# A decoder layer with a routed expert stage: first expert group of ten full tiles, second group of 25, combining behind the last tile

### What does this kernel compute?

```python
x = layernorm(x + self_attention(x))
x = layernorm(x + cross_attention(x, context))
# expert layer
logits = xf @ Wg.T + bg                      # xf: 1792 x 512, logits: 1792 x 8
vals, idx = top_k(logits, 2)
w = softmax(vals)
all_out = einsum('nd,ehd->neh', xf, We) + be # only the chosen two are needed
out = sum(take(all_out, idx) * w, axis=1)
x = layernorm(x + out)
```

### What does the change do?

The first group now runs only tiles that are certain to be full: 2240 pairs on 8 experts hold at least ten full tiles, and ten are run. The pairs that do not fit (the rest of each expert's rows, and the experts behind the tenth tile) are carried over and placed together with the second group's pairs, in 25 tiles; 35 in all. The placing of the second group covers 32 columns of pairs in place of 12, sits at tiles 4 to 8 in place of 9 to 15, and has some more links for the carrying. Combining is no longer interleaved: all rows of the tokens stay in a buffer each, and all 16 blocks are combined behind the last scatter, with the loads of the experts' rows issued without a wait between them; for six blocks ScalarE measures mean and variance in place of VectorE. The last output projection, sequence 6's transposes and its logits now precede the first tile's transposes on TensorE, and the loads of experts 6 and 7 are issued at tiles 3 and 6 in place of 0 and 1.

```diff
-MOE_TILES = tuple((2 * T * (hi - lo) + NE * (P - 1)) // P for lo, hi in GATE_TILES)
+FULL = -((NE * (P - 1) - 2 * T * GATE_TILES[0][1]) // P)
+MOE_TILES = (FULL, (2 * T * NT * B - FULL * P + NE * (P - 1)) // P)
...
-COMBINE_AT = MOE_AT[1] + 3
-COMBINED = {COMBINE_AT + 3 * t // 2: t for t in range(GATE_TILES[0][1])}
+ACT_MEASURED = (1, 3, 5, 7, 9, 11)
+Y_LOADS = ((0,), (1,), (2,), (3,), (4, 5), (6, 7), (8, 9), (10,), (11,), (12,), (13,), (14,), (15,))
...
-                pe.wait_ge(biased, head(STEPS - 1, H - 1))
+                pe.wait_ge(*copies(STEPS - 1, H - 2))
             for n in range(pairs):
-                last = nc.tensor.matmul(index_spot(g), row_hot[g][:, n, :], tokens[g][:, n, :, :].rearrange("p j w -> p (j w)"),
+                hot_rows = row_hot_a[:, n, :] if n < pairs_a else row_hot_b[:, n - pairs_a, :]
+                last = nc.tensor.matmul(index_spot(g), hot_rows, tokens[g][:, n, :, :].rearrange("p j w -> p (j w)"),
                                         start=n == 0, stop=n == pairs - 1)
             last.then_inc(index_full, 1)
 
...
+                return nc.vector.tensor_scalar(whole[0][:, :], counts, 0.0, None, ALU.add)
+            if k < 6:
+                return dve_ends(None, 0, k)
+            if k == 6:
+                nc.vector.tensor_scalar(ends[0][0][:, NE:], ends[0][1][:, NE - 1:2 * NE - 1], float(P), None, ALU.mult)
+                return nc.vector.tensor_scalar(limit[:, NE:], ends[0][1][:, NE:], float(FULL), float(P), ALU.min, ALU.mult)
+            if k == 7:
+                return nc.vector.tensor_tensor(place_a[:, :, :], ranks.rearrange("p (t e) -> p t e", e=NE),
+                                               over(ends[0][0][:, NE:], tile_a), ALU.add)
+            if k == 8:
+                return nc.vector.tensor_tensor(excluded[:, :, :], place_a[:, :, :], over(limit[:, NE:], tile_a), ALU.is_ge)
+            if k == 9:
+                return nc.vector.scalar_tensor_tensor(place_a[:, :, :], excluded[:, :, :], float(EXCLUDED), place_a[:, :, :],
+                                                      ALU.mult, ALU.add)
+            if k == 10:
+                return dve_pick(0, tile_a, 0, 0)
+            if k == 11:
...
+        def dve_carry(dve):
+
+
+            nc.vector.tensor_tensor(used[:, :], limit[:, NE:], limit[:, NE - 1:2 * NE - 1], ALU.subtract).then_inc(carry_step, 1)
+            nc.vector.tensor_copy(carry_b[:, :], whole[0][:, :]).then_inc(carry_step, 1)
+            dve.wait_ge(carry_step, 2)
+            nc.vector.tensor_tensor(carry_a[:, :], used[:, :], ends[0][0][:, NE:], ALU.add)
+            nc.vector.tensor_tensor(carry_b[:, :], carry_b[:, :], used[:, :], ALU.subtract).then_inc(carry_step, 1)
+            dve.wait_ge(carry_step, 3)
+            nc.vector.tensor_scalar(carry_a[:, :], carry_a[:, :], -1.0, -float(EXCLUDED), ALU.mult, ALU.add).then_inc(carry_step, 1)
+            nc.vector.tensor_scalar(carry_up[:, :], carry_b[:, :], float(P - 1), None, ALU.add).then_inc(carry_step, 1)
...
+
+            def token_rows(dram, t):
+                return dram.rearrange("b s d -> (b s) d")[t * T:t * T + T, :]
+
+            for t in range(LOW_X):
+                sp.dma_start(comb_x(t), token_rows(x2_dram, t)).then_inc(cx_in, 16)
+            sp.wait_ge(to_ready, 2)
+            sp.wait_ge(ends_ready, 6)
+            for t in range(LOW_X, NT * B):
+                sp.dma_start(comb_x(t), token_rows(x2_dram, t)).then_inc(cx_in, 16)
+            for n in range(Y_RING):
+                sp.wait_ge(y_placed[n], 16 * len(range(n, MT, Y_RING)))
+            for tiles in Y_LOADS:
+                for t in tiles:
+                    sp.dma_start(comb_y[:, t, :, :], y_dram[1 + 2 * t * T:1 + 2 * (t + 1) * T, :].rearrange("(p k) d -> p k d", k=2)
+                                 ).then_inc(cy_in[tiles], 16)
+            for t in range(NT * B):
+                sp.wait_ge(m_normed, t + 1)
+                sp.dma_start(token_rows(out, t), comb_x(t)).then_inc(out_stored, 16)
+            sp.wait_ge(out_stored, 16 * NT * B)
 
...
         def pe_experts(pe):
-            pe_last_output(pe, 1)
-            pe_turn_x(pe, 0)
+            pe_index(pe, 0)
             for f in range(2):
                 pe_turn_rows(pe, 6, f)
+            pe_last_output(pe, 1)
+            pe_logits(pe, 6)
+            pe_fold(pe, 6)
+            pe_turn_x(pe, 0)
             for j in range(MT):
                 if j + 1 < MT:
                     pe_turn_x(pe, j + 1)
                 pe_product(pe, j)
                 if j == 0:
-                    pe_logits(pe, 6)
-                if j == 1:
-                    pe_fold(pe, 6)
-                if j == 2:
                     for f in range(2):
                         pe_turn_rows(pe, 7, f)
+                if j == 1:
+                    pe_logits(pe, 7)
+                if j == 2:
+                    pe_fold(pe, 7)
                 if j == 3:
-                    pe_logits(pe, 7)
-                if j == 4:
-                    pe_fold(pe, 7)
-                if j == 8:
                     pe_rank(pe, 1)
-                if j == 14:
+                if j == 6:
                     pe_index(pe, 1)
 
...
+            def measure(t):
+
+
+                act.wait_ge(added, 2 * t + 2)
+                used_up, k = comb_y[:, t, 0, :], ACT_MEASURED.index(t)
+                nc.scalar.activation(used_up, comb_x(t), ACT.Identity, accum_out=m_stats[:, t, 0:1]).then_inc(m_summed, 1)
+                act.wait_ge(m_summed, 2 * k + 1)
+                nc.scalar.activation(m_mean_var[:, t, 0:1], m_stats[:, t, 0:1], ACT.Copy, scale=1.0 / D).then_inc(m_summed, 1)
+                act.wait_ge(m_summed, 2 * k + 2)
+                nc.scalar.activation(used_up, comb_x(t), ACT.Square, bias=m_mean_var[:, t, 0:1], scale=-1.0,
+                                     accum_out=m_stats[:, t, 1:2]).then_inc(m_squared, 1)
+                act.wait_ge(m_squared, 2 * k + 1)
+                nc.scalar.activation(m_mean_var[:, t, 1:2], m_stats[:, t, 1:2], ACT.Copy, scale=1.0 / D).then_inc(m_squared, 1)
+
...
             for j in range(MT):
                 if j + 1 < MT:
                     hi(j + 1)
                 if j == 0:
                     act_norm_rows(act, STEPS - 1)
-                    act.wait_ge(index_ready, 1)
-                    act.wait_ge(ends_ready, 2)
+                    for f in range(2):
+                        rows_split(act, 7, f, True)
+                if j == 2:
+                    act_logits(act, 7)
+                if j == 3:
+                    act.wait_ge(to_ready, 1)
+                    act.wait_ge(ends_ready, 3)
+                    act.wait_ge(carry_step, CARRIES)
                     load_expert(act, 6)
-                if j == 1:
-                    act_logits(act, 6)
+                if j == 6:
                     act.wait_ge(o_full, 2 * STEPS)
                     load_expert(act, 7)
...
+                if j in (12, 14):
+                    pair_weights((j - 12) // 2)
+            for b in range(B):
+                for t in range(NT * b, NT * b + NT):
+                    if t in ACT_MEASURED:
+                        measure(t)
+                if b:
+                    normalise(b - 1)
+            normalise(B - 1)
...
             def combine(t):
 
 
-                x, y = comb_x[:, t % CX_RING, :], comb_y[:, t % CY_RING]
-                dve.wait_ge(weight_step, 6)
-                dve.wait_ge(cx_in[t % CX_RING], 16 * (t // CX_RING + 1))
-                dve.wait_ge(cy_in[t % CY_RING], 16 * (t // CY_RING + 1))
+                x, y = comb_x(t), comb_y[:, t]
+                if t == 0:
+                    dve.wait_ge(weight_step, 6)
+                    dve.wait_ge(cx_in, 16 * NT * B)
+                for tiles in Y_LOADS:
+                    if t == tiles[0]:
+                        dve.wait_ge(cy_in[tiles], 16 * len(tiles))
                 for k in range(2):
                     if k:
                         dve.wait_ge(added, 2 * t + 1)
                     nc.vector.scalar_tensor_tensor(x, y[:, k, :], pair_w[:, 2 + k, t:t + 1], x, ALU.mult, ALU.add).then_inc(added, 1)
-                dve.wait_ge(added, 2 * t + 2)
-                nc.vector.bn_stats(m_stats[:, t, :], x).then_inc(m_measured, 1)
-                dve.wait_ge(m_measured, t + 1)
-                nc.vector.bn_aggr(m_mean_var[:, t, :], m_stats[:, t, :]).then_inc(m_averaged, 1)
-
-            lo(0)
-            for t in range(NT):
-                rows_split(dve, 6, t, False)
+                if t not in ACT_MEASURED:
+                    on_dve = t - len([n for n in ACT_MEASURED if n < t])
+                    dve.wait_ge(added, 2 * t + 2)
+                    nc.vector.bn_stats(m_stats[:, t, :], x).then_inc(m_measured, 1)
+                    dve.wait_ge(m_measured, on_dve + 1)
+                    nc.vector.bn_aggr(m_mean_var[:, t, :], m_stats[:, t, :]).then_inc(m_averaged, 1)
+
+            dve_scatter_index(dve, 0)
```

(197 more changed lines are left out.)

161 lines of the change are left out of this document (81 added, 80 removed).

### Where does the old version spend its time?

The page is one execution under the profiler, slowest core; times in us unless marked ns, Lnnn a source line. Parts: engine busy times, 40 slices in busy tenths (PEclk is TensorE's granted clock), DMA queues, the critical chain, the costliest instruction groups (busy, mean ns, idle before and its releaser), DMA issues. The chain is left out here.

```text
span 870.5 us, 19486 instructions
## 1 busy us (share of the span) xinstructions
PE 769.5 (88%) x5840; PEld 642.1 (74%) x5840; DVE 587.2 (67%) x2258; ACT 474.3 (54%) x1511; POOL 444.9 (51%) x633
## 2 busy tenths in 40 slices
PE   6698999999999999998989999999877999997710
PEld 6587888888888788887878787878655787875510
DVE  3677676776867677677777687787684465456534
ACT  4676767777776675666565666666643111121202
POOL 0155555646465363647465464646455456555522
PEclk9798999999999999999999999999889999999975
DMA  7875677776877655666546667564779964577653
GB/s 212 203 190 147 199 215 198 215 199 180 239 193 176 175 145 144 154 168 178 145 123 184 177 173 195 164 158 126 235 261 330 358 196 163 159 237 254 202 171 113
DMA packets 83385, 166.60 MB, mean 191 GB/s; under 512 B 14624, under 2 KB 39552, under 8 KB 82144
## 3 DMA queue, kind: packets, MB, share of 16 engines
q1 hardware_dynamic: 70240, 117.09, 50.3%
q10 hardware_dynamic: 6176, 25.86, 8.9%
q0 software_dynamic: 6880, 22.55, 7.7%
HBM read 75.51 MB, written 36.96 MB: 129 GB/s over the span
## 5 line engine op out<-in xcount | busy, mean ns | idle before, releaser
L909 ACT ACTIVATE probs<-probs,neg_max 112x224 f32<-112x224 f32 (+1 forms) x512 | 229.0, 450 | 72.5 <-DVE neg_max L1088 65.7
L1375 POOL TENSOR_TENSOR probs<-probs,recip 112x448 f32<-112x448 f32 x128 | 119.1, 935 | 150.8 <-DVE recip L1110 150.8
L1372 POOL TENSOR_TENSOR probs<-probs,recip 112x112 f32<-112x112 f32 (+1 forms) x256 | 114.0, 469 | 141.4 <-DVE recip L1110 141.3
L1088 DVE CUSTOM_DVE_ANT_0 probs<-score_bank,late_bias 112x224 f32<-112x224 f32 (+1 forms) x384 | 126.5, 366 | 80.4 <-PE turn_bank L703 78.2
L466 PE MATMUL proj_bank<-src_x,weights 128*128 128x224 f32 x1104 | 146.5, 282 | 2.0 <-DVE weights L888 2.0
L703 PE MATMUL turn_bank<-ident,probs 112*112 112x112 f32 x896 | 132.5, 265 | 12.7 <-ACT probs_t L921 5.9
L466 PEld LDWEIGHTS proj_bank<-src_x,weights 128*128 128x128 f32 x1104 | 134.0, 196 | 3.7 <-DVE src_x L816 2.3
L466 PE MATMUL proj_bank<-weights,attended 128*112 128x512 f32 x384 | 104.7, 415 | 4.1 <-DVE src_x L816 1.7
L691 PE MATMUL score_bank<-stack 96*112 96x224 f32 (+1 forms) x512 | 100.4, 278 | 9.0 <-DVE neg_max L1088 7.2
L923 DVE COPY probs_t<-turn_bank 112x448 f32<-112x448 f32 (+1 forms) x192 | 107.2, 558 | 0.0
L703 PEld LDWEIGHTS turn_bank<-ident,probs 112*112 112x112 f32 x896 | 95.1, 136 | 16.0 <-POOL probs L1372 10.0
(11 more groups left out here) (176 smaller groups left out, 1268.0 us busy)
## 6 DMA issues: line engine op xcount, KB each, us to landing
stack<-qk SPq DMA_DIRECT2D x378, 112.0 KB, 2.8
experts<-split_experts ACTq DMA_DIRECT2D x7, 2048.0 KB, 9.1
split_experts<-early_stage SPq DMA_DIRECT2D x20, 512.0 KB, 4.1
values<-values_next SPq DMA_DIRECT2D x32, 224.0 KB, 4.2
x_rows<-rows SPq DMA_DIRECT2D x16, 448.0 KB, 4.2
comb_y<-y_rows SPq DMA_DIRECT2D x16, 448.0 KB, 7.1
raw_early_stage<-in_experts ACTq DMA_DIRECT2D x20, 256.0 KB, 4.7
split_experts<-late_stage SPq DMA_DIRECT2D x8, 512.0 KB, 5.2
```

The lines of the kernel that those rows point to most:

```text
L909: last = nc.scalar.activation(probs[:, r, qt, 0:w], probs[:, r, qt, 0:w], ACT.Exp, bias=neg_max[:, r, qt:qt + 1], scale=-1.0, accum_out=ro ...
L1088: last = nc.vector.tensor_tensor_reduce(probs[:, r, qt, 0:w], score_bank[n % 2][0:T, qt * S:qt * S + w], bias[:, qt, 0:w], -SCALE, -MASKED ...
L1372: last = nc.gpsimd.tensor_tensor(probs[:, r, qt, 0:w], probs[:, r, qt, 0:w], recip[:, r, qt:qt + 1].broadcast_to((T, w)), ALU.mult)
L1375: last = nc.gpsimd.tensor_tensor(probs[:, r], probs[:, r], recip[:, r, :].rearrange("p (a b) -> p a b", b=1).broadcast_to((T, NT, S)), ALU ...
```

### How fast was the old version?

| what | value |
|---|---|
| time, median of 3 runs | 871.72 us (870.08 to 873.97) |
| profiled execution | 872.46 us, span 870.5 us, mean granted TensorE clock 0.955 |
| PE busy | 769.5 us, 88% of the span, 5840 matmuls |
| DVE (VectorE) busy | 587.2 us, 67% |
| ACT (ScalarE) busy | 474.3 us, 54% |
| POOL (GpSimd) busy | 444.9 us, 51% |
| HBM traffic | 75.51 MB read, 36.96 MB written |

### What was expected?

TensorE's tile products were taken to bound the kernel until interleaved combining, then GpSimd's and VectorE's in-order work. Tile 10 at 710, last product 792, combining from 803 for 34 us, 9 more: span 846, plus 1.5; forecast 847 us, range 836 to 860.

### Did it help?

The edit saved 3.6% of the run time.

The changed kernel takes 841.82 us (median of 4 runs, 841.03 to 843.53) against 872.10 for the kernel before (4 runs): a ratio of 0.9641, 95% interval 0.9606 to 0.9676. The profiled execution took 841.03 us, its span is 839.2 us.

A forecast was written before the change was run, and what follows sets the result against it.

The forecast's parts named there:

- Tile 10, the second group's first: Start of the second group: tile 10 starts at 710 us, 3 us later than before, for the longer placing chain.
- Twenty-five tiles at 3.27 us: TensorE's products from tile 10 on: 25 tiles at 3.27 us each bring the last product to about 792 us.
- The last transfer: Last scatter behind the last product: its transfer starts at 794 us and takes 4.2 us.
- the first additions: Start of combining behind the last scatter: after a first load of 4.4 us, it starts near 803 us.
- Combining in 34 us: VectorE behind the last tile: about 1.55 us for each of six blocks, 2.5 for each of ten, 34 us.
- The end, 9 us from VectorE's last merging: End of the kernel: 9 us from VectorE's last merging of statistics to the end, as before.
- The strongest way to slower: Tail: loads and stores keep 5 us a block, sixteen take 80 us, time about 880; slower overall given 0.07.
- The slowing of the last fifteen tiles: Last 15 tiles before the change: GpSimd's and VectorE's in-order work holds them to 4.7 us each, about 72 us.

### Why was the prediction right in its sum, and where its terms were off?

I forecast 847 us, faster; it is 841.8. The sum took off eight tiles and the slowing that the interleaved combining caused, and added ten blocks behind the last tile. The main cause of the gain is the eight tiles: with eight tiles run again the changed kernel took 871.2 us against 872.7 for the kernel before (ratio 0.9990, 0.9961 to 1.0018), so without fewer tiles nothing measurable remains. By the pace it is eight times 3.19, 25.5 us of a drop of 30.3; the other 5 are not shown to come from any one place, and the interval of that ratio spans about 3.4 us of gain to 1.6 of loss. By the program, the tiles could not be dropped with the combining left between them: pairs carried over come out of the second group's tiles, so no block of the first group is sure to be complete before the last of them. That is read from the code; no run tried it.

- Tile 10, the second group's first, was put at 710 us, 3 us later than before, for the longer placing; it started at 710.45. That the number came out is luck in part. From tile 0's product to tile 10's it took 45.1 us in place of 40.1, while tile 0 started 1.2 us earlier, and the 5.0 have several causes, of which only the first was foreseen: VectorE builds the second group's tables for 5 us (690.31 to 695.31) and tile 7 comes 6.3 us behind tile 6; the 16 loads of the tokens' rows (3.6 MB) slow the gathers from a median of 3.5 us to 7.4, and tiles 9 and 10 each come 5 us behind the tile before them (with these loads issued some 16 us later the stretch took 42.0 us, but the time stayed at 842); and tile 0's product took 4.69 us in place of the 3.04 before. Together they come to more than 5.0, since the kernel before lost time of its own here: its tile 4 came 6.05 us behind tile 3, that of the changed kernel 4.54. The timeline of the changed kernel for the first of these:

```profile
690.31 2.09 DVE L1359 TENSOR_SCALAR row_hot<-iota_h,row_f 112x128 bf16<-112x128 bf16 x12
...
692.32 0.98 DVE L1367 TENSOR_TENSOR tile_hot<-iota,tile_f 112x800 f32<-112x800 f32 x1
...
695.41 0.98 PE L643 MATMUL proj_bank<-tokens,row_hot 112*128 112x50 bf16 x32 [1.62 <-issue]
```

- Twenty-five tiles at 3.27 us: they cost 3.19. The 3.27 was a mean over 17 tiles of the kernel before with one step of 4.40 us among them, from tile 14 to tile 15, where the second group's index matmuls stand. It makes 2 us.
- The last transfer was put at 794 us and the first additions at 803; it was 790.84 and 797.10. The scatter took 2.7 us where I took 4.2 from a last scatter beside which stores and loads of blocks were under way, and the first load landed 3.5 us behind its issue, not 4.4.
- Combining in 34 us: it was 34.3. The term rested on VectorE's own durations and on ScalarE keeping pace. With all statistics on VectorE it took 38.0 us without a wait.
- The end, 9 us from VectorE's last merging: it was 7.9.
- The strongest way to slower was that loads in line with stores keep the pace of the old tail, 5 us a block: the danger is real, the price was too high. With loads held to four ahead and queued between the stores the changed kernel took 867.2 us, 3.7 us a block; part of that is ScalarE's order, which measures a later block before it normalises an earlier one. The changed kernel escapes it because every block has its buffer and all loads are issued before the first store.
- The slowing of the last fifteen tiles was put down to in-order work of VectorE and GpSimd, at 4.7 us a tile over "about 72 us"; from tile 27's start to the last scatter's transfer it is 73.1 us (762.60 to 835.73), which changes no term of the sum. With the combining taken out from between the tiles of the kernel before, tiles 28 to 42 took 51.2 us in place of 68.0, so the combining is shown to be the cause; the shares of the two engines are not parted. That kernel took 886.6 us, 1.5% more than before, since its tail grew by 28.3 us. Moving the combining alone loses in the old tail. In the rebuilt tail, with all loads issued ahead and ScalarE's help, at 43 tiles, it took 19.2 us from the tiles behind tile 10 and added 13.2 at the end; the way from tile 0 to tile 10, 5.8 us longer (45.9 against 40.1), took the rest back.

### What carries over to other kernels?

Before giving a gain to a schedule, put back the amount of work that was taken out: here eight tiles explain the result, and the moves around them cancel. Interleaved work that holds up the main stream is worth moving behind it only if the tail then runs at an engine's own pace: here ten blocks cost 16.8 us between the tiles, 28.3 in the old tail and some 13 in the rebuilt one. Check that no load stands in a queue behind a store that waits for the result of earlier loads, and look whether an engine's program puts a later block's work before what an earlier block's store waits for. A mean pace read from a short tail whose blocks were loaded together is no pace for a long one.

### What did the runs show of the hardware?

Sixteen direct loads of 224 KB doubled the time of the indirect gathers beside them, from issue to landing, at both places where they were put: a median of 7.4 us with the loads issued from 699 us, and of 7.2 us with the loads issued from 714.5 us; in that second run the gathers issued ahead of the loads took 3.5 us. The Trainium skill, page "DMA: Bandwidth & Descriptors", section "Issuing engines are not separate DMA queues", says that DMAs started by SyncE, ScalarE or GpSimd run on the same 16 DMA engines and interleave; these runs agree (loads from SyncE's queue, gathers from GpSimd's).

TensorE was idle from 657.5 to 660.5 us in the changed kernel and had short work behind it; its granted clock was then 0.60 of full speed on the mean from 665 to 670 us, mostly the lower of its two levels (1.2 and 2.4 GHz), where the kernel before had 1.00, and tile 0's product took 4.69 us against 3.04. The rows of 665 to 670 us, before and after (us, busy us and count of each engine, granted clock, DMA share, GB/s):

```profile
665.00:670.00 5.00, 4.49 (x29) 3.63 (x28) 4.35 (x9) 1.86 (x4) 0.94 (x1) 1.00 0.89 307
```

```profile
665.00:670.00 5.00, 4.61 (x13) 3.63 (x14) 3.83 (x31) 1.56 (x3) 0.04 (x1) 0.60 0.85 337
```
